# Ranking of a graph's edges by source, moved from the preparation into the first layer's loop, one column a group

## The chip, the cores and the metric

The kernel runs on one core of one Trainium2 chip. The metric is device time in microseconds (us) of one execution. The core's engines are named as in the profile: PE (TensorE, the matmuls; PEld its weight loads), DVE (VectorE), ACT (ScalarE), POOL (GpSimd, which also issues every indirect DMA), SP (SyncE, which here only issues direct DMAs). Each engine executes its own instructions in order; engines wait for each other on semaphores.

## The reference

Two layers of a graph network on 100,000 nodes of 128 features with 125,000 edges (12,500 random pairs in both directions, and a loop at every node), sorted by destination:

```
edge_index = jnp.stack([src, dst])
h = jnp.maximum(_layernorm(x, axis=-1), 0.0)
x = x + _L0_gnn_ref(h, edge_index, ...)   # relu([x_dst, x_src - x_dst] W1 + b1) W2 + b2, maximum per destination
h = jnp.maximum(_layernorm(x, axis=-1), 0.0)
x = x + _L1_gnn_ref(h, src, dst, ...)     # means over incoming and over outgoing edges, then a GRU cell
```

The first layer needs the edges grouped by destination only. The second needs them grouped by destination and by source.

## The kernel before

Nodes are worked in 261 groups of 384 (`GROUP`, three tiles of 128). The program has three stages that do work, one after the other, with a barrier of all engines between them.

**Preparation, `prepare_sorted` (L575).** The edges lie as 128 partitions of 992 columns. DVE drops the loops and packs the others to the left, so that some 200 to 240 columns a partition stay. Two products are made. For the destinations: the runs of a group are fetched by six indirect DMAs into `pieces`, and a chain of DVE operations (L1000 to L1020) turns them into `in_lists` and `resets` in DRAM. For the sources: each edge gets a rank within its source's group, and is scattered to the row `group * 128 + rank` of `lists_src` in DRAM. The ranking goes column by column in a run-time loop of 15 turns of 16 columns (`RING` x `PART`): DVE compares the column's group numbers with 0 to 261 (`B`, L961), PE multiplies with a triangular matrix and adds to running counts in PSUM (three matmuls a column, L808, L813, L817), DVE picks each edge's rank out of PSUM (L966) and makes positions (L980 to L983), and POOL issues one indirect scatter a column (L773). Behind the loop the list is read back (`filled`), turned into row numbers (`row_i`, L1031 to L1033) and stored as `rows_src`. In the program the destinations' chain L1000 to L1020 stands behind the ranking loop on DVE.

**Kernels that are skipped.** Between the preparation and the first layer stand three blocks for unsorted or unusual inputs; each loads a flag and jumps over itself.

**First layer, `layer_max_sorted` (L2070).** One software-pipelined loop over the groups, written by `fixed_loop` (L85): 24 groups written out, then four turns of 56 groups, then 13 groups and the drain. Each engine has a list of stages with a lag; in step n it does stage s for group n minus the lag. The lists set the order of the work:

```
POOL: gather (lag 2: two indirect DMAs, L2214), gathered_rows (4: two tensor_scalars, L2223), carried (9: q_rows, L2230)
PE:   turn_rows (5), results (7), messages (6), mlp (5), turn_gains (6)
DVE:  add_x (8), scales (4), shifts (4), statistics1 (8), one_hot (6), statistics (3), run_maximum (6), gains (6), averages (3)
ACT:  deviation (4), gains_turned (7), hidden (6), columns (5), normalize (4), normalize1 (9)
```

A chain goes round every step: DVE `averages` (L2374) release ACT `deviation` (L2245), behind which ACT does `gains_turned` (L2267), which releases PE `results` (L2319 to L2325), behind which PE does `messages` (L2308), for which DVE `run_maximum` (L2395) waits before `gains` and the next `averages`. POOL's `carried` waits for ACT's `normalize1` (L2274).

**Second layer, `layer_gru_sparse`.** It reads `rows_src`, `lists_src`, `in_lists` and what the first layer stored (`q_dram`, `h1_dram`).

Of the kernel before, what the change touches and what calls it, by code (L numbers as in the profile page):

```python
# [29 lines left out]
RMAX = bass.bass_isa.ReduceOp.max  # L30

# [74 lines left out]
def build(nc, n_nodes, n_edges, x, src, dst, weights, out):  # L106
# [19 lines left out]
    with ctx:  # L126
# [444 lines left out]
        layer_max_sorted(nc, locals())  # L571
# [3 lines left out]
def prepare_sorted(nc, env):  # L575
# [18 lines left out]
    with ExitStack() as ctx:  # L594
# [51 lines left out]
        entries = sb("entries", [P, COLS, 4], F16)  # L646
        place = sb("place", [P, COLS])
        iota_g = sb("iota_g", [P, GP], F16)
# [3 lines left out]
        filled = sb("filled", [P, G, 4], F16)  # L652
        list_i = sb("list_i", [P, G], I32)
        list_n = sb("list_n", [P, G])
        row_i = sb("row_i", [P, G, 2], I32)
        red = sb("red", [P, 8])
        kept = sb("kept", [P, 2])
        kept_i = sb("kept_i", [P, 4], I32)
# [7 lines left out]
        out_n = sb("out_n", [P, G])  # L666
        B = sb("B", [P, 4, GP], BF16)
        prod = sb("prod", [P, 4, G])
        kb = sb("kb", [P, RING, 2, PART // 2])
        pb = sb("pb", [P, RING, 2, PART // 2])  # L670
        rk = sb("rk", [P, RING, 2, PART // 2])
        full = sb("full", [P, RING, 2, PART // 2])
        pos = sb("pos", [P, RING, 2, PART // 2], I32)
        ent = sb("ent", [P, RING, 2, PART // 2, 4], F16)
        zero_b = sb("zero_b", [P, P], BF16)
        zero_g = sb("zero_g", [P, GP], BF16)
        rank_ps = [ps(f"rank{k}") for k in range(2)]
# [5 lines left out]
        s_kept, s_kmax, s_trips, s_fill, s_runs, s_span, s_in = (sem(q) for q in ("kept", "kept_max", "trips", "cleared", "runs_ready", "spans", "in_counts"))  # L683
        s_start, s_before, s_at, s_first, s_turned, s_run_at = (sem(q) for q in ("row_starts", "rows_before", "rows_found", "runs_found", "runs_turned", "run_numbers"))
        s_stored, s_pieces, s_lists = (sem(q) for q in ("runs_stored", "runs_gathered", "in_lists_ready"))
        s_zero, s_oh, s_rank, s_read, s_last, s_pos, s_chain = (sem(q) for q in ("sums_cleared", "onehot", "ranks", "read", "sums_final", "positions", "columns"))
        s_scat = [sem(f"scattered{h}") for h in range(RING)]
        s_out, s_go, s_filled, s_rows = sem("edges_out"), sem("go"), sem("lists_filled"), sem("rows_ready")
# [4 lines left out]
        def _(sp):  # L693
# [10 lines left out]
            sp.wait_ge(s_trips, 1)  # L704
            trips = sp.value_load(kept_i[0:1, 1:2], min_val=1, max_val=MAX_TRIPS)
# [10 lines left out]
            for h in range(RING):  # L716
                sp.wait_ge(s_scat[h], trips * (PART * 16))
                sp.sem_inc(s_go, 1)
            sp.dma_start(filled[:, :, :], lists[1][0:G * P, :].rearrange("(p g) e -> p g e", p=P)).then_inc(s_filled, 16)
            sp.wait_ge(s_rows, 1)  # L720
            sp.dma_start(rows_dram[1].rearrange("(p g) i -> p g i", p=P), row_i[:, :, :]).then_inc(s_out, 16)
            sp.wait_ge(s_out, 16 + 32 * ((WHOLE > 0) + (LEFT > 0)))
# [3 lines left out]
        def _(pool):  # L726
# [9 lines left out]
            G_.iota(iota_g[:, :], pattern=[[1, GP]], base=0, channel_multiplier=0, allow_small_or_imprecise_dtypes=True).then_inc(s_const, 1)  # L736
            G_.iota(iota_gf[:, :], pattern=[[1, G]], base=0, channel_multiplier=0, allow_small_or_imprecise_dtypes=True).then_inc(s_const, 1)
            G_.iota(iota_s[:, :], pattern=[[1, SPAN]], base=0, channel_multiplier=0, allow_small_or_imprecise_dtypes=True).then_inc(s_const, 1)
            G_.iota(list_i[:, :], pattern=[[1, G]], base=0, channel_multiplier=G).then_inc(s_const, 1)
# [3 lines left out]
            G_.memset(zero_b[:, :], 0.0).then_inc(s_const, 1)  # L743
            pool.wait_ge(s_const, 13)
# [10 lines left out]
            pool.wait_ge(s_trips, 1)  # L755
            trips = pool.value_load(kept_i[0:1, 1:2], min_val=1, max_val=MAX_TRIPS)
            pool.wait_ge(s_fill, 16)
            pool.sem_inc(s_go, 1)
# [8 lines left out]
            with pool.Fori(0, trips) as i:  # L767
                for h in range(RING):
                    pool.wait_ge(s_pos, RING * i + h + 1)
                    pool.sem_inc(s_go, 1)  # L770
                    for k in range(2):
                        for u in range(PART // 2):
                            G_.indirect_dma_start(  # L773
                                out=lists[1][:, :], out_offset=bass.IndirectOffsetOnAxis(ap=pos[:, h, k, u:u + 1], axis=0),
                                in_=ent[:, h, k, u, :], in_offset=None,
                                bounds_check=G * P - 1, oob_is_err=False).then_inc(s_scat[h], 16)

        @block.tensor
        def _(pe):
            T = nc.tensor  # L780
            N = RING * PART
            pe.wait_ge(s_const, 17)
# [16 lines left out]
            mm.then_inc(s_turned, 1)  # L799
            pe.wait_ge(s_trips, 1)  # L800
            trips = pe.value_load(kept_i[0:1, 1:2], min_val=1, max_val=MAX_TRIPS)
            pe.wait_ge(s_zero, 1)
            for k in range(2):
                T.matmul(rank_ps[k][:, 0:G], zero_b[:, :], zero_g[:, 0:G], start=True, stop=False, skip_group_check=True)

# [23 lines left out]
        def _(v):  # L829
# [127 lines left out]
            def onehot(q, i):  # L957
                h, u, k = q // PART, q % PART // 2, q % 2
                if q >= 4:
                    v.wait_ge(s_last, i * N + q - 3)  # L960
# [1959 lines left out]
```

## Time and profile before

| | |
|---|---|
| median of 3 runs | 3286.92 us (3286.53 to 3290.49) |
| the profiled execution | 3292.27 us, span 3290.3 us |
| busy over the span | PE 86%, DVE 87%, POOL 74%, ACT 62% |
| preparation, to the first weight load of the first layer | 0 to 467.4 us |
| first layer, first weight load to last store issued | 467.4 to 1667.3 us |
| second layer, from its first weight load | 1675.6 to 3290.3 us |

Busy shares over the whole span mix three stages with different limits; what one stage costs has to be read from that stage alone. An engine's idle time is listed with what released it; "issue" there means that nothing shown in the profile was waited for.

### The profile page before, as it was taken

Reading aid. Unit: us, or ns where it says so; the run is one execution under the profiler, and the core shown is the slowest. Engines: PE = TensorE matmul, PEld = TensorE weight load, DVE = VectorE, ACT = ScalarE, POOL = GpSimd, SP = SyncE. Lnnn points to the kernel's source line nnn. Section 1 sums busy time; section 2 is a strip of 40 time slices with the busy share of each in tenths; the row PEclk is TensorE's granted clock in tenths of the full one; section 3 lists DMA queues with packets and bytes.
Section 4 is the critical chain, followed back from the end, with each engine's and each line's share of the span. In section 5 each row is a group of like instructions: output and inputs, shape, how many; then the busy total and the mean of one; then the engine's idle time right before and its main releaser. Section 6 shows DMA issues by size and latency. Waiting matters only on the chain. (4 is left out here: it accounts for less than half of the span.)

```text
span 3290.3 us, 82422 instructions
## 1 busy us (share of the span) xinstructions
PE 2823.5 (86%) x17489; PEld 1809.0 (55%) x17489; DVE 2864.6 (87%) x11028; ACT 2049.6 (62%) x4445; POOL 2446.0 (74%) x2888
## 2 busy tenths in 40 slices
PE   1355529999999999999939999999999999999998
PEld 0122217777777777777725555555555555555554
DVE  8866649998899899899959999999999999999998
ACT  0000009988999899899926666666666666666665
POOL 1477748888888788788838777777777777777774
PEclk9855559999999999999969999999999999999999
DMA  0000015555555555555626666666656666566564
GB/s 22 13 1 1 1 49 165 181 177 174 175 179 182 167 180 181 169 180 182 183 72 168 166 168 167 167 164 165 166 167 167 166 162 167 167 167 166 162 168 124
DMA packets 551493, 472.74 MB, mean 144 GB/s; under 512 B 255762, under 2 KB 524833, under 8 KB 551176
## 3 DMA queue, kind: packets, MB, share of 16 engines
q1 hardware_dynamic: 493128, 365.94, 38.4%
q0 software_dynamic: 58048, 103.50, 11.8%
q14 instruction: 232, 1.90, 0.2%
q8 instruction: 85, 1.39, 0.2%
HBM read 313.07 MB, written 156.06 MB: 143 GB/s over the span
## 5 line engine op out<-in xcount | busy, mean ns | idle before, releaser
L2597 POOL DMA_INDIRECT s_rows<-h_dram,s_idx x1044 | 996.2, 954 | 293.2 <-issue 255.6
L2214 POOL DMA_INDIRECT m_xg<-in_x_dram,m_lst x522 | 508.0, 973 | 138.5 <-issue 80.0
L2717 PE MATMUL sp_g<-s_wb,s_hT 128*128 128x512 f16 x2349 | 608.7, 379 | 0.0
L2730 PE MATMUL sp_g<-s_proj,s_onehot 128*128 128x384 f16 x3132 | 594.1, 326 | 0.0
L2730 PEld LDWEIGHTS sp_g<-s_proj,s_onehot 128*128 128x128 f16 x3132 | 306.3, 98 | 172.0
L2705 PE MATMUL sp_p<-s_wq,s_dT 128*128 128x384 f16 x1566 | 344.6, 329 | 45.1 <-DVE s_proj L2840 19.1
L2644 ACT ACTIVATE s_ru<-sp_g,s_unscale 128x768 f32<-128x768 f32 x261 | 235.2, 901 | 189.8 <-PE sp_g L2730 188.4
L2274 ACT ACTIVATE m_h1s<-m_x1s,m_nm,m_rs 128x128 f32<-128x128 f32 x783 | 328.0, 488 | 2.0 <-DVE m_nm L2388 2.0
L2251 ACT ACTIVATE m_h<-m_x,m_nm,m_rs 128x128 f32<-128x128 f32 x783 | 328.4, 493 | 0.5 <-DVE m_nm L2388 0.5
L2245 ACT ACT_TABLE_LOAD x1 | 1.3, 1283 | 482.0 <-DVE m_mv L2374 482.0
L773 POOL DMA_INDIRECT lists_src<-p_ent,p_pos x240 | 237.7, 990 | 79.6 <-issue 69.2
L2717 PEld LDWEIGHTS sp_g<-s_wb,s_hT 128*128 128x128 f16 x2349 | 208.6, 98 | 158.5 <-issue 0.8
L2294 PE MATMUL mp_t<-ident_f,m_h 128*128 128x128 f32 x1305 | 199.9, 285 | 109.1 <-ACT m_h L2251 60.2
L2230 POOL TENSOR_TENSOR m_q_rows<-m_x1s,m_h1s 128x384 f32<-128x384 f32 x261 | 259.9, 996 | 44.1 <-ACT m_h1s L2274 32.7
L2648 ACT ACTIVATE sp_g<-s_pre,s_unscale 128x384 f32<-128x384 f32 x261 | 152.6, 584 | 205.6 <-DVE s_pre L2858 204.9
L2301 PE MATMUL mp_h<-m_hT,m_w1a 128*128 128x512 f32 x522 | 268.4, 596 | 0.8 <-ACT m_hT L2257 0.8
L2633 ACT ACTIVATE s_proj<-sp_p,s_share 127x384 f16<-127x384 f32 x261 | 151.7, 581 | 174.3 <-PE sp_p L2705 174.3
L2605 POOL TENSOR_TENSOR s_diff<-s_rows 128x256 f32<-128x256 f32 x261 | 193.2, 740 | 80.2 <-DVE s_split L2834 71.7
L2223 POOL TENSOR_SCALAR m_h<-m_xg,m_rs,m_nm 128x128 f32<-128x128 f32 x522 | 229.6, 449 | 15.5 <-DVE m_nm L2388 3.6
L2705 PEld LDWEIGHTS sp_p<-s_wq,s_dT 128*128 128x128 f16 x1566 | 111.2, 97 | 226.7 <-DVE s_proj L2840 125.5
L2294 PEld LDWEIGHTS mp_t<-ident_f,m_h 128*128 128x128 f32 x1305 | 140.5, 142 | 156.7 <-issue 86.8
L2325 PE MATMUL mp_x<-m_gain_rows,m_onehot 128*128 128x128 f32 x1566 | 219.1, 276 | 0.0
(288 smaller groups left out, 6984.0 us busy)
## 6 DMA issues: line engine op xcount, KB each, us to landing
m_x<-in_x_dram SPq DMA_DIRECT2D x261, 192.0 KB, 3.1
h_dram<-m_h1s SPq DMA_DIRECT2D x261, 192.0 KB
q_dram<-m_q_rows SPq DMA_DIRECT2D x261, 192.0 KB
s_h_rows<-h_dram SPq DMA_DIRECT2D x261, 192.0 KB
s_q_rows<-q_dram SPq DMA_DIRECT2D x261, 192.0 KB
out_dram<-s_out_rows SPq DMA_DIRECT2D x261, 192.0 KB
s_erow<-lists_src SPq DMA_DIRECT2D x261, 128.0 KB
m_reset<-resets SPq DMA_DIRECT2D x261, 64.0 KB
```

What stands on the lines that cost most here:

```text
L773: G_.indirect_dma_start(out=lists[1][:, :], out_offset=bass.IndirectOffsetOnAxis(ap=pos[:, h, k, u:u + 1], axis=0), in_=ent[:, h, k, u, :] ...
L2214: G_.indirect_dma_start(out=xg[:, st.slot(4), q, :], out_offset=None, in_=x[:, :], in_offset=bass.IndirectOffsetOnAxis(ap=lst[:, st.slot(U ...
L2230: G_.tensor_tensor(q_rows[:, st.slot(4), :], x1s[:, st.slot(4), :], h1s[:, st.slot(4), :], ALU.add).then_inc(S["q"], 1)
L2251: A.activation(h[:, st.slot(2), q, :], x3[:, st.slot(UN), q, :], ACT.Identity, bias=nm[:, st.slot(4), q:q + 1], scale=rs[:, st.slot(4), q: ...
L2274: A.activation(h1s[:, st.slot(4), q * D:(q + 1) * D], x1s[:, st.slot(4), q * D:(q + 1) * D], ACT.Relu, bias=nm[:, st.slot(4, -NEXT), 5 + q ...
L2294: mm = T.transpose(ps_t[:, column * P:(column + 1) * P], h[:, st.slot(2), q, :], ident_f[:, :])
L2301: T.matmul(ps_h[:, 0:4 * P], w1a[:, :], hT[:, s2, 0:4 * P], start=True, stop=True)
L2597: G_.indirect_dma_start(out=rows[:, s4, q, :], out_offset=None, in_=h1_dram[0:G * GROUP, :], in_offset=bass.IndirectOffsetOnAxis(ap=idx[:, ...
L2644: A.activation(ru[:, st.slot(2), :, :], ps_g[st.slot(2)][:, :, 0:2 * D], ACT.Sigmoid, scale=unscale[:, :]).then_inc(S["ru"], 1)
L2705: mm = T.matmul(ps_p[:, 0:H3], dT[:, s2, (2 * k + of) * P:(2 * k + of + 1) * P], wq[:, w, k, :], start=(q == 0), stop=(q == 2))
L2717: T.matmul(bank[:, t, :], hT[:, st.slot(4), of, t * P:(t + 1) * P], wb[:, w, :], start=(q == 0), stop=False, skip_group_check=True)
L2730: mm = T.matmul(ps_g[s2][:, t, 0:H3], onehot[:, st.slot(4), k, t * P:(t + 1) * P], proj[:, s2, k, w, :], start=False, stop=(k == 1 and w = ...
```

## The change

The ranking loop, its read-back and its row numbers leave `prepare_sorted`. The preparation keeps only the first 261 columns of the group number, place and entry of each edge (`out_group`, `out_place`, `out_entry`). `layer_max_sorted` gets five new stages, on DVE, PE and POOL, that rank one column in each step, for the first 248 columns (`ranked_columns`); POOL issues one scatter a step. The two gathers and the two `gathered_rows` of a step stay on POOL. A partition that keeps more than 248 columns would send the program to the general kernels. The first layer now stands directly behind the preparation, and the blocks that are skipped stand behind it; it has semaphores of its own, which are cleared behind it. The read-back and the row numbers stand at its end.

```diff
@@ prepare_sorted: pool, tensor, vector, sync
-            with pool.Fori(0, trips) as i:
-                for h in range(RING):
-                    pool.wait_ge(s_pos, RING * i + h + 1)
...
-                            G_.indirect_dma_start(out=lists[1][:, :], ...).then_inc(s_scat[h], 16)
...
-            v.wait_ge(s_kmax, 1)
-            link(V.tensor_scalar(kept_i[:, 0:1], kept[:, 1:2], float(RING * PART - 1), None, ALU.add))
...
+            link(V.tensor_copy(out_group[:, :], quot[:, 0:G]))
+            link(V.tensor_scalar(out_place[:, :], quot[:, 0:G], float(P), None, ALU.mult))
+            halves_of(cur[:, 1, 0:G], out_entry[:, :, 0], out_entry[:, :, 1])
...
@@ layer_max_sorted
+                G_.iota(iota_g[:, :], pattern=[[1, GP]], ...).then_inc(S["const"], 1)
+                G_.iota(list_i[:, :], pattern=[[1, G]], ...).then_inc(S["const"], 1)
+                G_.memset(zero_b[:, :], 0.0).then_inc(S["const"], 1)
+                G_.memset(zero_g[:, :], 0.0).then_inc(S["const"], 1)
...
+                def scatter(st):
+                    after(pool, "slots", st)
+                    pool.wait_ge(S["entries"], st.i * (SPAN // BATCH) + st.c // BATCH + 1)
+                    G_.indirect_dma_start(out=out_lists[:, :], out_offset=...slot_i[:, st.slot(4), 0:1]...,
+                                          in_=entry[:, st.c // BATCH % 2, st.slot(BATCH), :], ...).then_inc(d_scat[st.slot(4)], 16)
-                fixed_loop(pool, G, [(2, gather), (4, gathered_rows), (9, carried)], SPAN)
+                fixed_loop(pool, G, [(2, gather), (4, gathered_rows), (3, scatter, REST), (9, carried)], SPAN)
...
+                def ranks(st):
+                    after(pe, "member", st)
+                    T.matmul(ps_r[:, 0:G], before[:, :], in_group[:, st.slot(4), 0:G], ...).then_inc(S["ranks"], 1)
+                def counts(st):
+                    after(pe, "read", st)
+                    T.matmul(ps_r[:, 0:G], not_before[:, :], in_group[:, st.slot(4), 0:G], ...).then_inc(S["last"], 1)
-                fixed_loop(pe, G, [(5, turn_rows), (7, results), (6, messages), (5, mlp), (6, turn_gains)], SPAN)
+                fixed_loop(pe, G, [(5, turn_rows), (7, results), (2, counts, REST), (1, ranks, REST), (6, messages), (5, mlp), (6, turn_gains)], SPAN)
...
+                def members(st):
+                    V.tensor_scalar(in_group[:, st.slot(4), :], iota_g[:, :], out_group[:, bass.ds(st.t, 1)], None, ALU.is_equal)...
+                def entries(st):
+                    if st.c % BATCH == 0:
+                        V.tensor_copy(entry[:, st.c // BATCH % 2, :, :], out_entry[:, bass.ds(st.t, BATCH), :])...
+                def read_ranks(st):
+                    after(v, "ranks", st)
+                    V.tensor_tensor_reduce(picked[:, st.slot(2), :], in_group[...], ps_r[:, 0:G], 1.0, 0.0, ALU.mult, ALU.add, rank[...])...
+                def slots(st):
+                    V.tensor_scalar(slot_i[:, st.slot(4), :], rank[:, st.slot(4), :], float(P - 1), out_place[:, bass.ds(st.t, 1)], ALU.min, ALU.add)...
-                fixed_loop(v, G, [(8, add_x), (4, scales, NEXT), (4, shifts, NEXT), (8, statistics1), (6, one_hot), (3, statistics), (6, run_maximum),
-                                  (6, gains), (3, averages, NEXT)], SPAN)
+                fixed_loop(v, G, [(8, add_x), (4, scales, NEXT), (4, shifts, NEXT), (8, statistics1), (0, members, REST), (6, one_hot),
+                                  (1, read_ranks, REST), (3, statistics), (6, run_maximum), (0, entries, REST), (6, gains), (2, slots, REST),
+                                  (3, averages, NEXT)], SPAN)
...
@@ layer_max_sorted, sync, behind its loop
+                sp.dma_start(filled[:, :, :], out_lists[0:G * P, :]...).then_inc(d_rows, 16)
+                sp.wait_ge(S["list_rows"], 1)
+                sp.dma_start(rows_dram[1]..., row_i[:, :, :]).then_inc(d_rows, 16)
+                sp.wait_ge(d_rows, 32)
```

On POOL, one step in the turns of the first layer's loop before (`m_xg` the gathered tiles, `m_h` the normalised rows, `m_q_rows` what `carried` makes):

```order
L2214 DMA m_xg<-in_x_dram,m_lst 128x128 x2
L2147 ISA
L2223 TENSOR_SCALAR m_h<-m_xg,m_rs,m_nm 128x128 x2
L2147 REGISTER_ALU
L2152 ISA
L2230 TENSOR_TENSOR m_q_rows<-m_x1s,m_h1s 128x384
```

and one step of the changed kernel:

```order
L2133 DMA m_xg<-in_x_dram,m_lst 128x128 x2
L2049 REGISTER_ALU
L2142 TENSOR_SCALAR m_h<-m_xg,m_rs,m_nm 128x128 x2
L2049 REGISTER_ALU
L2150 DMA lists_src<-m_entry,m_slot_i 32639744x4
L2049 REGISTER_ALU
L2054 ISA
L2158 TENSOR_TENSOR m_q_rows<-m_x1s,m_h1s 128x384
```

The scatter stands between the two `m_h` operations and `m_q_rows`, so every later POOL operation of the step and of all following steps stands behind it.

On DVE, the middle of a step before, from `one_hot` to `averages`:

```order
L2406 TENSOR_SCALAR m_onehot<-m_iota_loc,m_lst 128x384
L2364 BN_STATS m_stats<-m_x 128x6 x3
L2364 BN_STATS m_stats<-m_xg 128x6 x2
L2395 SCALAR_TENSOR_TENSOR m_runmax<-m_reset,mp_m 128x128
L2401 TENSOR_TENSOR m_gain<-m_runmax,mp_m 128x128
L2147 ISA
L2374 BN_AGGR m_mv<-m_stats 128x2 x8
```

and the same stretch of the changed kernel, which begins one stage earlier with `members` (`m_in_group`; `mp_r` is the PSUM tile of the running counts, `m_rank` the rank picked from it):

```order
L2302 TENSOR_SCALAR m_in_group<-m_iota_g,out_group 128x262
L2373 TENSOR_SCALAR m_onehot<-m_iota_loc,m_lst 128x384
L2314 ISA m_picked,m_rank<-m_in_group,mp_r 128x261
L2314 ISA m_rank 128x1
L2054 ISA
L2054 REGISTER_ALU
L2331 BN_STATS m_stats<-m_x 128x6 x3
L2331 BN_STATS m_stats<-m_xg 128x6 x2
L2362 SCALAR_TENSOR_TENSOR m_runmax<-m_reset,mp_m 128x128
L2368 TENSOR_TENSOR m_gain<-m_runmax,mp_m 128x128
L2321 REGISTER_ALU
L2321 TENSOR_SCALAR m_slot_i<-m_rank,out_place 128x1
```

DVE now takes something from PE twice a step: the ranks, ahead of the five `m_stats` operations, and the messages (`mp_m`) behind them as before.

On PE, the part of a step between `results` (`mp_x`) and `mlp` (`mp_h`) before:

```order
L2319 MATMUL mp_x<-m_b_wide,m_ones_p 128x384
L2322 MATMUL mp_x<-m_w,m_hid 128x128 x3
L2325 MATMUL mp_x<-m_gain_rows,m_onehot 128x128 x3
L2308 MATMUL mp_m<-m_hid,m_w 128x256
L2301 MATMUL mp_h<-m_hT,m_w1a 128x512
```

and in the changed kernel:

```order
L2259 MATMUL mp_x<-m_b_wide,m_ones_p 128x384
L2262 MATMUL mp_x<-m_w,m_hid 128x128 x3
L2265 MATMUL mp_x<-m_gain_rows,m_onehot 128x128 x3
L2226 MATMUL mp_r<-m_in_group,not_before 128x261
L2049 REGISTER_ALU
L2221 MATMUL mp_r<-m_in_group,before 128x261
L2248 MATMUL mp_m<-m_hid,m_w 128x256
```

The two ranking matmuls stand behind the seven of `results` and ahead of the messages.

## Rows read from the trace of the kernel before

**Rows 1.** Busy us by stage: PE, PEld, DVE, ACT, POOL; then TensorE's clock.

```profile
125.10:425.50 300.40, 179.53 (x722) 68.59 (x722) 190.78 (x1080) 0.00 (x0) 225.36 (x229) 0.59 0.02 1
...
498.00:1667.70 1169.70, 1095.98 (x6998) 871.01 (x6996) 1052.63 (x5718) 1048.01 (x2593) 977.37 (x1284) 0.99 0.58 176
```

**Rows 2.** Timeline of POOL, one step of the first layer: start, duration, [idle before].

```profile
673.88 1.00 POOL L2214 DMA_INDIRECT m_xg<-in_x_dram,m_lst  x1
675.19 0.94 POOL L2214 DMA_INDIRECT m_xg<-in_x_dram,m_lst  x1 [0.31 <-DMA q_dram<-m_q_rows]
676.18 0.88 POOL L2223 TENSOR_SCALAR m_h<-m_xg,m_rs,m_nm 128x128 f32<-128x128 f32 x2
677.03 0.99 POOL L2230 TENSOR_TENSOR m_q_rows<-m_x1s,m_h1s 128x384 f32<-128x384 f32 x1
678.18 1.00 POOL L2214 DMA_INDIRECT m_xg<-in_x_dram,m_lst  x1 [0.16 <-issue]
```

**Rows 3.** Instructions on m_x1s (ns, first and last start), and waits before them.

```profile
L2230 POOL TENSOR_TENSOR m_q_rows<-m_x1s,m_h1s x261: 984/995/1010, 506.6 to 1666.2; 128x384 f32<-128x384 f32 x131
...
  ACT m_h1s L2274: 32.7, 56
```

**Rows 4.** Timeline of all engines, from one add_x of the first layer to the next.

```profile
1003.42 0.52 DVE L2412 TENSOR_TENSOR m_x1s<-m_x,mp_x 128x384 f32<-128x384 f32 x1
...
1004.09 0.32 PE L2319 MATMUL mp_x<-m_b_wide,m_ones_p 96*128 96x384 bf16 x1
...
1005.49 0.66 DVE L2364 BATCH_NORM_STATS2 m_stats<-m_x 128x6 f32<-128x128 f32 x3
...
1005.59 0.60 PE L2308 MATMUL mp_m<-m_hid,m_w 128*128 128x256 f32 x2
...
1006.46 0.40 DVE L2395 TENSOR_TENSOR_SCAN m_runmax<-m_reset,mp_m 128x128 f32<-128x128 f32 x1
...
1007.77 0.52 DVE L2412 TENSOR_TENSOR m_x1s<-m_x,mp_x 128x384 f32<-128x384 f32 x1
```

**Rows 5.** Groups by line of the ranking loop, 125 to 425 us.

```profile
L773 POOL DMA_INDIRECT lists_src<-p_ent,p_pos x229 | 225.5, 985 | 76.3 <-issue 66.1 <-DVE p_pos L983 10.1
L966 DVE CUSTOM_DVE_ANT_0 p_prod<-p_B,pp_rank 128x261 f32<-128x261 bf16 x240 | 101.6, 423 | 10.8 <-PE pp_rank L808 10.8
```

**Rows 6.** Timeline of DVE within the ranking loop, start to start.

```profile
251.49 0.43 DVE L966 CUSTOM_DVE_ANT_0 p_prod<-p_B,pp_rank 128x261 f32<-128x261 bf16 x1
...
251.84 0.31 DVE L961 TENSOR_SCALAR p_B<-p_iota_g,p_kb 128x262 bf16<-128x262 f16 x1
252.06 0.15 DVE L980 TENSOR_SCALAR p_full<-p_rk 128x4 f32<-128x4 f32 x1
```

**Rows 7.** Timeline of the preparation: last fetch of pieces, and its end.

```profile
122.42 1.46 POOL L765 DMA_INDIRECT p_pieces<-in_runs,p_run_at  x1 [0.31 <-issue]
...
425.55 0.96 DVE L1000 TENSOR_TENSOR p_joined<-p_pieces 128x768 int32<-128x768 int32 x1
...
440.62 0.31 SPq L715 DMA_DIRECT2D resets<-p_reset_rows  x1
442.93 0.37 SPq L719 DMA_DIRECT2D p_filled<-lists_src  x1
...
446.84 0.36 SPq L721 DMA_DIRECT2D rows_src<-p_row_i  x1
467.36 0.35 SPq L2164 DMA_DIRECT2D m_w1a<-in_W_dram  x1
```

**Rows 8.** The six fetches of p_pieces: us from issue to landing.

```profile
DMA to landing us min/median/max: 2.8/3.4/3.8
```

**Rows 9.** Timeline, last store of the first layer and first load of the second.

```profile
1667.33 0.33 SPq L2191 DMA_DIRECT2D q_dram<-m_q_rows  x1
1675.62 0.34 SPq L2525 DMA_DIRECT2D s_w_in<-in_W_in_dram  x1
```

**Rows 10.** Busy time in the drain of the first layer (columns as in Rows 1).

```profile
1655.50:1659.50 4.00, 2.39 (x16) 1.80 (x16) 2.94 (x17) 2.18 (x6) 0.99 (x1) 1.00 0.35 122
```

More of the change, by code:

```diff
@@ L30, with ranked_columns @@
 RMAX = bass.bass_isa.ReduceOp.max
+def ranked_columns(groups):
+    turns = (groups - PEEL * UN) // (7 * UN)
+    return PEEL * UN + turns * 7 * UN if turns > 0 else groups
 def sizes(n_nodes, n_edges):
@@ L2084, in layer_max_sorted @@
     x, q_dram, h1_dram = (env[k] for k in ("x", "q_dram", "h1_dram"))
[L2085 removed]
+    ident_f, unfit_i, in_lists, resets = (env[k] for k in ("ident_f", "unfit_i", "in_lists", "resets"))
+    out_group, out_place, out_entry, other_i = (env[k] for k in ("out_group", "out_place", "out_entry", "other_i"))
+    before, not_before, out_lists, rows_dram = env["before"], env["not_before"], env["lists"][1], env["rows_dram"]
+    COLUMNS_OUT = ranked_columns(G)
+    REST = COLUMNS_OUT - G
+    GP = G + G % 2
+    BATCH = 4
     SPAN = 7 * UN
@@ L2129, in layer_max_sorted, with sem @@
         q_rows = sb("q_rows", [P, 4, GROUP])
+        iota_g = sb("iota_g", [P, GP], F16)
+        zero_b = sb("zero_b", [P, P], BF16)
+        zero_g = sb("zero_g", [P, GP], BF16)
+        in_group = sb("in_group", [P, 4, GP], BF16)
+        picked = sb("picked", [P, 2, G])
+        rank = sb("rank", [P, 4, 1])
+        slot_i = sb("slot_i", [P, 4, 1], I32)
+        entry = sb("entry", [P, 2, BATCH, 4], F16)
+        filled = sb("filled", [P, G, 4], F16)
+        list_i = sb("list_i", [P, G], I32)
+        list_n = sb("list_n", [P, G])
+        row_i = sb("row_i", [P, G, 2], I32)
+        out_n = sb("out_n", [P, G])
+        most = sb("most", [P, 2])
         ps_t = ps("t", 1024)
         ps_h = ps("h", 1024)
-        ps_m, ps_g, ps_x = (ps(q) for q in ("m", "g", "x"))
+        ps_m, ps_g, ps_x, ps_r = (ps(q) for q in ("m", "g", "x", "r"))
         names = ("weights const prep bn mv std rs h hg tn hT hidep hide msge scan gain scT gT oh "
                  "xp x1 bn1 h1 q go").split()
-        like = dict(xp="ext", gT="hi", q="O")
-        S = {q: env["named"](f"a_{like.get(q, q)}") for q in names}
-        d_lst, d_x, d_gat = ([env["named"](f"a_{q}{k}") for k in range(4)] for q in ("ent_in", "x_in", "gathered"))
-        d_rst = [env["named"](f"a_{q}") for q in ("sorted", "srt", "idx", "pe")]
-        d_q, d_h1 = ([env["named"](f"a_{q}{k}") for k in range(2)] for q in ("x1_out", "h1_out"))
+        names += "columns zero member ranks read last slots entries list_rows".split()
+        mine = []
+        def sem(name):
+            mine.append(nc.alloc_semaphore(name="m_" + name))
+            return mine[-1]
+        S = {q: sem(q) for q in names}
+        d_lst, d_rst, d_x, d_gat, d_scat = ([sem(f"{q}{k}") for k in range(4)] for q in ("list_in", "reset_in", "x_in", "gathered", "scattered"))
+        d_q, d_h1 = ([sem(f"{q}{k}") for k in range(2)] for q in ("x1_out", "h1_out"))
+        d_rows = sem("out_rows")
         block = ctx.enter_context(nc.Block())
```

231 lines of the change are left out of this document (81 added, 150 removed).

## The prediction

> **What bounds the kernel now.** Begin with the busy time by stage, because the share over the whole span mixes stages that have nothing in common. In the ranking loop (125 to 425 us) no engine is near full: POOL is busy 225 of 300 us, DVE 191, PE 180 at a clock of 0.59 (the lower of its two levels for most of the time), ACT nothing [rows 1]. In the first layer PE, DVE, ACT and POOL are all busy between 84% and 94% at a clock of 0.99 (the full 2.4 GHz) [rows 1]. So the change takes work out of a stage where it leaves engines idle and puts it into a stage where none has much to spare. The second layer is untouched.
>
> Which engine sets the step of the first layer is read from a timeline, not from shares. POOL's step runs from 673.88 to 678.18, which is 4.30 us, and it is closed: two gathers with about 0.3 between them, two `m_h` operations, `m_q_rows`, and 0.16 before the next gather [rows 2]. Nothing in it is a wait for another engine's data, since the 0.16 and 0.3 return in every step. DVE's round, from one `add_x` to the next, is 4.35 us in the step shown [rows 4]. The two limits lie side by side. Over the whole layer `m_q_rows` starts 261 times between 506.6 and 1666.2, so the mean step is 1159.6 / 260 = 4.46 us, 0.16 above POOL's closed step; POOL's waits for ACT's `m_h1s` make up 32.7 / 261 = 0.13 of that [rows 3].
>
> **What is taken away.** The destinations' chain starts at 425.55 in program order behind the ranking loop, although its input was there long before: the last fetch of pieces was issued at 122.42 and lands 3.4 us later (median of six), at 125.8 [rows 7, 8]. The chain now begins there, 299.7 us earlier. Behind its last store, issued at 440.62, the preparation also read the list back and stored `rows_src`, issued at 446.84 [rows 7]; that is another 6.2 us. Together 305.9 us go.
>
> **What is added outside the loop.** The read-back appears again behind the first layer. From issuing it (442.93) to issuing the store of the row numbers (446.84) took 3.9 us, and the store must land in either kernel [rows 7]; SP issues it behind the last `q_dram` store, so all 3.9 are on the path. The three blocks that are skipped move from one passage to the other: the first passage took 467.36 - 446.84 = 20.5 us, the second 1675.62 - 1667.33 = 8.3 [rows 7, 9], and their sum stays. New in it is one clearing of semaphores with a barrier: above nothing, below a whole second passage of 8.3; I take 2, since a clearing lies within the first passage already and that passage holds four blocks besides. At the head of the layer POOL makes four more small constants, before which no gather may start; they lie between nothing and four times the 0.99 of `m_q_rows`, the nearest POOL operation [rows 2]; I take 1.5, as each writes fewer elements. DVE's two extra operations there lie under the first gathers. Sum: 3.9 + 2 + 1.5 = 7.4. The fixed part is -305.9 + 7.4 = **-298.5 us**. It breaks even when a step with a column costs 298.5 / 248 = 1.20 us more than 4.46.
>
> **What a step costs more on POOL.** One scatter. In the ranking loop one took 0.985 us [rows 5]. Ahead of it, behind the `m_h` pair, I expect the 0.16 that an indirect DMA shows behind arithmetic; behind it the 0.05 from the end of a gather (676.13) to `m_h` (676.18) [rows 2]. `m_q_rows` now starts 0.03 before the `m_h` pair ends (677.03 against 677.06), which it can't do across the scatter. So 0.16 + 0.985 + 0.05 + 0.03 = 1.22, and POOL's closed step becomes 5.52. Behind the scatter are queued `m_q_rows`, for whose store SP waits, and all later gathers. The bounds: 0.985 alone below; above, the 0.31 that stands between two indirect DMAs [rows 2] in place of 0.16, which makes 1.37.
>
> Of the 0.16 between closed step and mean I keep half. The wait for `m_h1s` should mostly go, because `m_q_rows` is asked for 1.22 later in POOL's step; stalls where the loop turns remain. Mean step 5.52 + 0.08 = 5.60, which is 1.14 more than 4.46. For 248 columns: **+283 us**.
>
> **What it costs on DVE and PE.** This part is costed at nothing, because POOL's longer step covers it, and the cover is thin. Follow the round. PE's `results` begin 0.67 behind the start of `add_x` and its messages follow at 1005.59 [rows 4]. Two matmuls of 261 columns now come first, each no longer than the 0.32 of the one with 384 columns [rows 4]; between 0 and 0.64, I take 0.4 until the ranks are out, at 1005.99 on that clock. DVE reached the statistics at 1005.49 [rows 4]; `members` takes 0.22 from start to start [rows 6], so it arrives at 1005.71 and waits 0.28. Reading the ranks takes 0.35 from start to start [rows 6]. From the statistics to the next `add_x` took 2.28 [rows 4]; `slots` and a quarter of an `entries`, each about the 0.15 of a small operation [rows 6], add 0.19. The round is 1005.99 + 0.35 + 2.28 + 0.19 - 1003.42 = 5.39, which is 0.13 under POOL's 5.52. If nothing overlaps, it is 0.64, 0.43 and the same rest, 5.71. A wait that is late here is late next at `run_maximum`, the gains, and PE's `results` of the following step.
>
> At one place the Trainium skill speaks against the change. The row first: in the ranking loop 240 comparisons of the kind of `members` ran beside the scatters, and a scatter still took 0.985 [rows 5], like the 0.94 to 1.00 of a gather in the layer [rows 2]. The skill (DMA: Bandwidth & Descriptors, SWDGE vs HWDGE vs iDMA) says that GpSimd writes descriptor rings in SBUF while it makes an indirect DMA, and that VectorE shuts it out of that memory in its 2-port mode. By it each `members` could hold a scatter for its whole length; by the row it doesn't. That the last fetch of pieces took 1.46 beside long DVE operations [rows 7] agrees with the rule.
>
> **The sum.** 3292.3 (the profiled execution) - 298.5 + 283 = 3276.8. The median of the runs shown is 5.4 below that execution, so I predict **3271 us**, 0.5% faster.
>
> **The rivals.**
> - *DVE and PE set the step* (slower). `read_ranks` waits for PE ahead of the statistics, in the middle of the round. For it speaks that DVE's round is 4.35 already and that POOL is only 0.13 above it afterwards. It decides against the change from a mean step of 5.66. At the unlapped 5.71 with the 0.16 of now it is 5.87: 248 x 1.41 = 350, +51, 3338.
> - *The gap ahead of the scatter is the long one* (slower). 1.37 in place of 1.22: 248 x 0.15 = 37 more, 3308. Against it speaks that the scatter follows arithmetic.
> - *VectorE holds up the descriptors* (slower): each `members` adds its 0.31 [rows 6] to a scatter, 248 x 0.31 = 77 more, 3348. The 0.985 of the ranking loop speaks against it. This is what the Trainium skill's rule above (DMA: Bandwidth & Descriptors) would bring.
> - *Part of the scatter is free.* Its gaps vanish and all slack is used: 4.30 + 0.985 - 4.46 = 0.83, 205 us, 3193.
> - *TensorE's clock falls*, as PE has pauses of over a microsecond a step. PE's 1096 us over 261 groups are 4.2 a step [rows 1]; at half the clock the step is at least 8.4, some 3950 us. In the drain PE was busy 2.39 of 4.00 us and kept 1.00 [rows 10], so nearly excluded.
> - *The general path is taken*, if a partition kept more than 248 columns: excluded, as the ranking read 240 [rows 5].
>
> **Chances.** The measurement of this kernel can tell about 0.2%, 6.6 us. Forecast, a step of 0.95 to 1.18 more: 0.45, faster. Between 1.18 and 1.23, where gain and cost cancel: 0.15, same. DVE and PE set the step 0.22, long gap 0.07, held descriptors 0.04, clock 0.01: slower, 0.34 in all. Partly free: 0.06, faster. So faster 0.51, same 0.15, slower 0.34. The range from 3225 to 3335 stands for 0.95 to 1.39 more a step, from well inside the free case to just below the unlapped round; about 0.1 lies on either side. If it is faster, 3235 to 3280.
>
> **What will show it.** The weight load of the first layer at about 160 us or earlier (the skipped blocks come later). `m_q_rows` at a step of about 5.5 in timelines, a scatter near 0.99 with 0.16 ahead of it, POOL without waits, DVE waiting a quarter microsecond for `mp_r` each step. If instead POOL waits for `m_slot_i`, `m_rs` or `m_h1s`, DVE and PE set the step. A scatter above 1.2 means held descriptors. The prediction fails if the mean step lies above 5.66, or if the two passages sum to much more than 31 us.

## The result, and the profile after

| | before | after |
|---|---|---|
| median of 3 runs, us | 3286.92 | 3335.38 (3334.27 to 3338.54) |
| ratio after / before, 95% interval | | 1.0146 [1.0130, 1.0163] |
| profiled execution, its span, us | 3292.3, 3290.3 | 3338.54, 3336.8 |
| mean step of the first layer, us | 4.460 | 5.790 |

The changed kernel is 1.5% slower. The prediction was 0.5% faster, 3271 us, in a range up to 3335: the forecast has the wrong sign, and the time lies just outside. What happened is close to its first rival, DVE and PE setting the step at 3338.

The fixed part first. These are SP's rows of the changed kernel in the order of time (start, duration), the end of the preparation and the end of the first layer; they answer to [rows 7, 9].

```profile
138.78 0.57 SPq L697 DMA_DIRECT2D resets<-p_reset_rows  x1
142.65 0.37 SPq L2071 DMA_DIRECT2D m_w1a<-in_W_dram  x1
...
1697.69 0.33 SPq L2098 DMA_DIRECT2D q_dram<-m_q_rows  x1
1698.35 0.34 SPq L2104 DMA_DIRECT2D m_filled<-lists_src  x1
1702.28 0.33 SPq L2106 DMA_DIRECT2D rows_src<-m_row_i  x1
1723.58 0.34 SPq L2505 DMA_DIRECT2D s_w_in<-in_W_in_dram  x1
```

The first layer's first weight load comes 324.7 us earlier than at 467.36 [rows 7]. Reading the list back takes 3.93, as forecast. The two passages sum to 3.87 + 21.30 = 25.2, where 30.8 was forecast.

The mean step is read as before from `m_q_rows`: first and last start, 260 steps between them.

```profile
L2158 POOL TENSOR_TENSOR m_q_rows<-m_x1s,m_h1s x261: 985/1001/1017, 191.1 to 1696.6; 128x384 f32<-128x384 f32 x131
...
  ACT m_h1s L2202: 30.3, 58
```

(1696.6 - 191.1) / 260 = 5.790, 1.33 more than [rows 3]. Put on the 248 steps with a column this is 1.39 each, where 1.14 was forecast. The wait for `m_h1s`, of which most was to go, is still 30.3 us.

Next, one step of all engines in the changed kernel, from one `add_x` to the next, POOL's part and DVE's and PE's together. It answers to [rows 2] and [rows 4].

```profile
1002.42 0.52 DVE L2379 TENSOR_TENSOR m_x1s<-m_x,mp_x 128x384 f32<-128x384 f32 x1
...
1002.53 1.01 POOL L2158 TENSOR_TENSOR m_q_rows<-m_x1s,m_h1s 128x384 f32<-128x384 f32 x1
...
1003.08 0.32 PE L2259 MATMUL mp_x<-m_b_wide,m_ones_p 96*128 96x384 bf16 x1 [0.41 <-ACT m_gain_rows L2195]
...
1003.70 0.99 POOL L2133 DMA_INDIRECT m_xg<-in_x_dram,m_lst  x1 [0.16 <-DVE m_nm L2355]
...
1004.58 0.28 PE L2226 MATMUL mp_r<-m_in_group,not_before 128*128 128x261 bf16 x1
...
1004.69 0.28 PE L2221 MATMUL mp_r<-m_in_group,before 128*128 128x261 bf16 x1
...
1004.81 0.59 PE L2248 MATMUL mp_m<-m_hid,m_w 128*128 128x256 f32 x2
...
1005.16 0.43 DVE L2314 CUSTOM_DVE_ANT_0 m_picked<-m_in_group,mp_r 128x261 f32<-128x261 bf16 x1 [0.29 <-PE mp_r L2221]
...
1005.52 0.67 DVE L2331 BATCH_NORM_STATS2 m_stats<-m_x 128x6 f32<-128x128 f32 x3
...
1005.98 0.87 POOL L2142 TENSOR_SCALAR m_h<-m_xg,m_rs,m_nm 128x128 f32<-128x128 f32 x2
...
1007.02 1.04 POOL L2150 DMA_INDIRECT lists_src<-m_entry,m_slot_i  x1 [0.17 <-POOL m_h L2142]
...
1007.27 0.33 PE L2253 MATMUL mp_g<-ident_f,m_gain 128*128 128x128 f32 x1 [0.57 <-DVE m_gain L2368]
...
1008.04 0.52 DVE L2379 TENSOR_TENSOR m_x1s<-m_x,mp_x 128x384 f32<-128x384 f32 x1
1008.09 1.01 POOL L2158 TENSOR_TENSOR m_q_rows<-m_x1s,m_h1s 128x384 f32<-128x384 f32 x1
```

POOL's step is near the forecast: the scatter of 1.04 with 0.17 ahead of it, and 5.56 from one `m_q_rows` to the next, where 5.52 was worked out. But DVE's round is 5.62, not 5.39, and so 0.06 longer than POOL's: here POOL does not set the step. DVE arrives at the ranks and waits 0.29 for PE; PE in turn waits 0.57 for the gains, which stand behind the ranks on DVE. The changed kernel's waits from 200 to 1300 us say the same for most of the layer (us in total, times, longest):

```profile
PE mp_g L2253 <- DVE m_gain L2368: 128.2, 182, 2.0
...
DVE m_picked L2314 <- PE mp_r L2221: 92.9, 174, 2.2
...
PE mp_x L2259 <- ACT m_gain_rows L2195: 72.3, 178, 0.8
```

The step shown is a plain one. Every fourth step holds an `entries`, and many of these look like the following stretch of the changed kernel.

```profile
704.94 1.00 POOL L2158 TENSOR_TENSOR m_q_rows<-m_x1s,m_h1s 128x384 f32<-128x384 f32 x1
704.95 1.03 DVE L2308 COPY m_entry<-out_entry 128x16 f16 x1
...
705.90 0.27 DVE L2368 TENSOR_TENSOR m_gain<-m_runmax,mp_m 128x128 f32<-128x128 f32 x1
...
706.23 0.33 PE L2253 MATMUL mp_g<-ident_f,m_gain 128*128 128x128 f32 x1 [1.38 <-DVE m_gain L2368]
...
707.59 1.34 PE L2262 MATMUL mp_x<-m_w,m_hid 128*128 128x128 f32 x6
```

A copy of 16 numbers a partition takes 1.03 us and ends with POOL's addition. The gains behind it are late, PE stands still for 1.38, and then its six matmuls take 1.34, not the 0.83 of other steps. The busy times around it (PE, PEld, DVE, ACT, POOL; then TensorE's granted clock) show why the matmuls are slow:

```profile
704.00:707.40 3.40, 1.88 (x11) 1.08 (x10) 3.29 (x17) 1.23 (x5) 2.91 (x4) 1.00 0.24 76
707.40:710.20 2.80, 2.77 (x14) 2.70 (x15) 1.50 (x7) 2.80 (x7) 2.58 (x4) 0.56 0.76 231
710.20:713.70 3.50, 3.24 (x16) 2.31 (x14) 2.70 (x18) 0.72 (x2) 2.73 (x4) 0.86 0.04 7
713.70:719.35 5.65, 4.68 (x32) 3.59 (x30) 4.78 (x29) 4.03 (x10) 4.20 (x6) 1.00 0.44 140
```

After the pause the granted clock falls to 0.56, near the lower of its two levels (1.2 of 2.4 GHz), and it comes back within some 6 us. DVE's timeline, from `add_x` to `add_x` over 192 to 1643 us, sorts the steps so: 166 below 5.8 (mean 5.59), 21 from 5.8 to 6.1 (5.96), 32 from 6.1 to 6.5 (6.25, all of them with an `entries` above 0.5 us), 23 from 6.5 to 8 (6.95), and the four turns of the loop (9.45). In 18 of the 23 steps from 6.5 to 8 the granted clock is 0.74 to 0.77, and 16 of these stand right behind a step with a held copy, one that took above 0.5 us. By their lengths the 37 steps with a held copy are together some 26 us longer than as many plain ones, and the 16 slow ones behind them some 22 us.

### The profile page after: what moved, and what is told of

Read it like the earlier page. It is cut to its first block and busy times, and to the rows that moved or that the text cites. A ratio compares the mean times of both kernels' runs of the same rounds, so it can differ in the third digit from the quotient of the medians.

```text
span 3336.8 us, 83027 instructions
## 1 busy us (share of the span) xinstructions
PE 2776.1 (83%) x17264; PEld 1817.5 (54%) x17264; DVE 2895.9 (87%) x11001; ACT 2048.2 (61%) x4445; POOL 2490.2 (75%) x2897
## 3 DMA queue, kind: packets, MB, share of 16 engines
q8 instruction: 89, 1.46, 0.2%
## 5 line engine op out<-in xcount | busy, mean ns | idle before, releaser
L2173 ACT ACTIVATE m_std<-m_mv,m_eps 128x8 f32<-128x8 f32 x266 | 80.1, 301 | 457.1 <-DVE m_mv L2341 456.4
L2150 POOL DMA_INDIRECT lists_src<-m_entry,m_slot_i x248 | 256.2, 1033 | 54.2 <-issue 45.1
L2158 POOL TENSOR_TENSOR m_q_rows<-m_x1s,m_h1s 128x384 f32<-128x384 f32 x261 | 260.7, 999 | 44.3 <-ACT m_h1s L2202 30.3
L2142 POOL TENSOR_SCALAR m_h<-m_xg,m_rs,m_nm 128x128 f32<-128x128 f32 x522 | 260.4, 504 | 29.6 <-DVE m_nm L2355 18.9
L2585 POOL TENSOR_TENSOR s_diff<-s_rows 128x256 f32<-128x256 f32 x261 | 192.8, 739 | 81.5 <-DVE s_split L2814 73.2
L2685 PEld LDWEIGHTS sp_p<-s_wq,s_dT 128*128 128x128 f16 x1566 | 111.2, 97 | 226.1 <-DVE s_proj L2820 125.8
L2265 PE MATMUL mp_x<-m_gain_rows,m_onehot 128*128 128x128 f32 x1566 | 229.3, 285 | 0.0
L2262 PE MATMUL mp_x<-m_w,m_hid 128*128 128x128 f32 x1566 | 226.2, 282 | 0.0
L2253 PE MATMUL mp_g<-ident_f,m_gain 128*128 128x128 f32 x261 | 84.9, 325 | 168.9 <-DVE m_gain L2368 168.7
```

The lines of the kernel that those rows point to most:

```text
L2142: G_.tensor_scalar(h[:, st.slot(2), q, :], xg[:, st.slot(4), q - 3, :], rs[:, st.slot(4), q:q + 1], nm[:, st.slot(4), q:q + 1], ALU.mult, ...
L2158: G_.tensor_tensor(q_rows[:, st.slot(4), :], x1s[:, st.slot(4), :], h1s[:, st.slot(4), :], ALU.add).then_inc(S["q"], 1)
L2685: mm = T.matmul(ps_p[:, 0:H3], dT[:, s2, (2 * k + of) * P:(2 * k + of + 1) * P], wq[:, w, k, :], start=(q == 0), stop=(q == 2))
```

## The experiments

The theory: the round through DVE and PE sets the step, because `read_ranks` waits for PE in the middle of it, ahead of the statistics and the gains, and because `entries` is held beside POOL's `m_q_rows`. The rival: POOL's step with the scatter sets it, and the other waits lie beside it. Mean steps are worked out as above, from the first and last start of `m_q_rows`.

**What each part costs alone.** Three kernels leave parts of the ranking out. No ranking at all:

```diff
-POOL: (3, scatter, REST)   PE: (2, counts, REST), (1, ranks, REST)
-DVE:  (0, members, REST), (1, read_ranks, REST), (0, entries, REST), (2, slots, REST)
```

> The changed kernel with no ranking anywhere: all six stages are left out of the first layer, and the source lists stay empty. It measures the fixed part by itself. Both theories: the step of 4.46 us of the kernel before returns, and the time is that kernel's less the 298.5 us of the prediction's fixed part, about 2988 us (2978 to 2998).

Measured 2979.8 us (one run; span 2978.0), step (1337.2 - 182.1) / 260 = 4.443. That is 312.3 us of span less than before; 4.5 of it are the slightly shorter steps, so the fixed part is worth -307.8 where the prediction had -298.5.

Only the scatter, on constant rows:

```diff
-                    after(pool, "slots", st)
-                    pool.wait_ge(S["entries"], ...)
+                    landed(pool, d_scat, st, back=4)
-PE: counts, ranks   DVE: members, read_ranks, entries, slots
```

> The changed kernel with one scatter a step on GpSimd and nothing else of the ranking: no members, ranks, read-out, slots or entries; it stores constant entries in constant rows, so the lists hold no edges. Theory (the round through VectorE and TensorE makes 5.79 of a step that POOL alone would hold at 5.54): the mean step is 5.5 to 5.6 us and the run 3255 to 3275 us. Rival (the scatter itself costs POOL what was missed, 1.39 us a column): the mean step stays at 5.75 to 5.8 and the run near 3330.

Measured 3255.95 us (span 3254.2), step 5.479. The scatter on POOL alone costs 3254.2 - 2978.0 = 276.2 us, 1.114 a column. The prediction's +283 was right to 7 us. The mean step lies just under the 5.5 to 5.6 that was expected, because the steps at both ends hold no column: from 300 to 1450 us the median step, from one `add_x` to the next, is 5.55.

Everything but the scatter, and the waits for its landing with it:

```diff
-                    G_.indirect_dma_start(out=out_lists[:, :], ...).then_inc(d_scat[st.slot(4)], 16)
```

> The changed kernel without the scatter on GpSimd: members, ranks, read-out and slots are computed as before, but nothing is stored in the source lists (they stay empty, so the second layer works on empty lists). Theory (the round through VectorE and TensorE sets the step of 5.79 us): POOL's step falls back to 4.3, yet the mean step from one m_q_rows to the next stays at 5.4 to 5.8 us, so the first layer shortens by no more than 100 us of 1506. Rival (POOL's step with the scatter in it sets the step): the mean step falls to 4.5 to 4.7 us and the first layer to about 1190 us.

Measured 3297.09 us (span 3295.3), step 5.628. POOL's own work is back at that of before, and yet the step is 5.63: POOL now stands still ahead of `m_q_rows`, 226 times. These are the instructions on that tile and the idle time before them in the kernel without the scatter:

```profile
L2154 POOL TENSOR_TENSOR m_q_rows<-m_x1s,m_h1s x261: 981/993/1002, 189.5 to 1652.8; 128x384 f32<-128x384 f32 x131
...
  ACT m_h1s L2198: 275.8, 226
```

So the parts on DVE and PE cost 317.3 us by themselves, held copies among them, which is more than the scatter does, and the two together 358.8. The term that was costed at nothing is 358.8 - 276.2 = 82.6 us (79.4 with the median run of the changed kernel, whose span is 3333.6). The rival falls. The plain round is not the same here, though: its median from 300 to 1450 us is 5.53, where the changed kernel has 5.64. Nearly all of that lies between the start of the gains and that of the averages, 0.45 against 0.55, where `slots` has lost its wait for a scatter's landing.

**The entries.** Copied by ACT, which waits most of the time for DVE:

```diff
-DVE: ... (6, run_maximum), (0, entries, REST), (6, gains) ...
+ACT: ... (9, normalize1), (0, entries, REST)
+    A.activation(entry[...], out_entry[:, bass.ds(st.t, BATCH), :] ..., ACT.Identity).then_inc(S["entries"], 1)
```

> Only the copy of the entries, one in four steps, moves from VectorE to ScalarE, which waits for VectorE 1.7 us a step. Theory (a VectorE-TensorE round of 5.63 us sets the step, and the copy, held for about 1 us beside m_q_rows of GpSimd, lengthens every fourth step and brings on falls of the clock): 28 to 47 us faster than the changed kernel, 3288 to 3307 us. Rival (POOL sets the step, the copy lies under it): no change, 3329 to 3342 us.

Measured 3298.54 us, 1.0025 [1.0014, 1.0035] of before, step 5.620. The gain on the changed kernel, 36.8 us between the medians, lies within the theory's range. Of its steps from 191 to 1644 us, 224 lie below 5.8 and only one between 6.5 and 8. But the plain step stays: its median from 300 to 1450 us is 5.63, hardly below the changed kernel's 5.64 and above the 5.55 of the scatter alone. Moving the copy takes the stretched steps away and leaves the round.

Or left on DVE, but copied earlier, beside POOL's gathers:

```diff
-DVE: (6, one_hot), (1, read_ranks, REST), (3, statistics), (6, run_maximum), (0, entries, REST), (6, gains)
+DVE: (6, one_hot), (0, entries, REST), (1, read_ranks, REST), (3, statistics), (6, run_maximum), (6, gains)
```

> The changed kernel with the copy of the entries still on VectorE, but earlier in the step: behind one_hot, beside GpSimd's gathers, not beside m_q_rows. Theory (GpSimd's two-input addition holds the copy until it is done): every copy takes 0.14 to 0.25 us, none near 1.0, no fall of the clock in the plain steps, and the time is that of the copy moved to ScalarE, 3288 to 3306 us. Rival (the copy is long in itself, by its address that changes with the loop): copies of 0.7 us in the mean as before, 3325 to 3342 us.

Measured 3299.38 us, 1.0023 [1.0014, 1.0033], the same as on ACT. This is the copy in the changed kernel (min, median, max in ns):

```profile
L2308 DVE COPY m_entry<-out_entry x62: 143/944/1604, 157.8 to 1586.2; 128x16 f16 x56, 128x16 f16<-128x16 f16 x6
```

and this is the same copy, with the same address, in the kernel where it stands earlier:

```profile
L2308 DVE COPY m_entry<-out_entry x62: 150/196/392, 156.3 to 1536.8; 128x16 f16 x56, 128x16 f16<-128x16 f16 x6
```

The place makes its length, not the copy (26 of the 62 are above the 0.25 that was expected, nearly all of them 0.26; the longest is 0.39).

**The reading of the ranks.** Only moved behind the gains; the entries stay where the change put them:

```diff
-DVE: (6, one_hot), (1, read_ranks, REST), (3, statistics), (6, run_maximum), (0, entries, REST), (6, gains), (2, slots, REST)
+DVE: (6, one_hot), (3, statistics), (6, run_maximum), (0, entries, REST), (6, gains), (1, read_ranks, REST), (2, slots, REST)
```

> Only VectorE's order changes: read_ranks stands behind the gains in the step, not ahead of the statistics; the copy of the entries stays on VectorE. Theory (the wait for the ranks in the middle of the round makes the round longer than POOL's step): the wait of about 0.45 us a step goes, the round falls to about 5.2 us, POOL's step of 5.48 to 5.6 us takes over, and the time is 3258 to 3290 us. Rival (the wait is slack that another wait would fill, what was lost is the entries copy alone): 3325 to 3342 us.

Measured 3262.23 us, 0.9918 [0.9902, 0.9935] of before, step 5.497. This one move turns the slower kernel into a faster one, near the 3271 of the forecast. Its span of 3260.0 is 5.8 above that of the scatter alone: of the 82.6 us it takes back 76.8. DVE no longer waits for the ranks, as its longest waits from 200 to 1500 us show:

```profile
DVE m_rs L2351 <- issue: 45.7, 209, 0.6
DVE m_x1s L2379 <- issue: 11.9, 3, 4.2
```

Between the medians it is 73.2. It also frees most of the copies (median 0.203 us): DVE's step now stands otherwise against POOL's, and they begin beside `m_h`. Then both edits together, the entries on ACT and the late read:

> Both single edits together: the copy of the entries on ScalarE and read_ranks behind the gains. Theory: POOL's closed step with the scatter, 5.48 us as in the run with the scatter alone, is all that is left: 3253 to 3275 us, the prediction's 3271 within it. Rival (the round still sets the step once the copy is gone): no better than the copy moved alone, 3290 to 3302 us.

Measured 3261.69 us, 0.9916 [0.9900, 0.9933], step 5.492: no more than the late read alone. The gains of the two edits do not add up, because the late read frees the copies too and already brings the step to the 5.479 of the scatter alone. Taken one behind the other, the copies' move and then the late read are worth about 37 us each between the medians.

**Versions that shorten POOL's step.** First, two more orders on top of both edits, `counts` and `ranks` behind the MLP on PE and `gains_turned` first on ACT:

```diff
-PE:  (5, turn_rows), (7, results), (2, counts, REST), (1, ranks, REST), (6, messages), (5, mlp), (6, turn_gains)
+PE:  (5, turn_rows), (7, results), (6, messages), (5, mlp), (2, counts, REST), (1, ranks, REST), (6, turn_gains)
-ACT: (4, deviation, NEXT), (7, gains_turned), ...
+ACT: (7, gains_turned), (4, deviation, NEXT), ...
```

> The two edits together, and two more orders: on TensorE counts and ranks behind the MLP, just ahead of turn_gains, and on ScalarE gains_turned ahead of deviation. They shorten the round through TensorE, ScalarE and VectorE and nothing on POOL. Theory (POOL's step sets the time once the round is under 5.48): within 6 us of the kernel with the two edits alone, 3250 to 3272 us. Rival (the round is still what ends last): 15 to 60 us less than that kernel.

Measured 3306.58 us, 1.0052 [1.0035, 1.0069], step 5.652: both expectations missed, it is 45 us slower than without these orders. The waits of this kernel, 200 to 1600 us, name the reason:

```profile
PE mp_x L2266 <- DVE m_x1s L2380: 295.2, 236, 1.8
...
DVE m_picked L2315 <- PE mp_r L2228: 113.7, 227, 1.2
```

The ranks come out late now, behind the MLP, and DVE waits for them again; `slots`, `averages` and `add_x` queue behind that wait, and PE's next `results` wait for `add_x`. With one gathered tile moved to ACT on top of it:

```diff
-POOL: for q in range(3, 5): G_.tensor_scalar(h[:, ..., q, :], xg[...], ...)
+POOL: for q in range(4, 5): G_.tensor_scalar(h[:, ..., q, :], xg[...], ...)
+ACT:  A.activation(h[:, st.slot(2), 3, :], xg[:, st.slot(4), 0, :], ACT.Identity, ...)
```

> The kernel with all four order edits, and one of the two gathered tiles normalized on ScalarE in place of GpSimd. Theory (POOL sets the step of that kernel): POOL's step loses one m_h of 0.44 us and comes to about 5.05, the step is 5.05 to 5.25 us and the time 3140 to 3205 us, faster than both kernels. Rival (ScalarE with a fifth tile, or VectorE busy 4.7 us a step, ends last instead): a step above 5.35, 3230 to 3270 us.

Measured 3307.44 us, 1.0057 [1.0040, 1.0074], step 5.641. Both expectations missed here too. That one `m_h` less on POOL brings nothing shows that the round of that order holds the step, and not POOL.

The same tile on the kernel with the two edits alone:

> The kernel with the entries on ScalarE and read_ranks behind the gains, and one of the two gathered tiles normalized on ScalarE. Theory (POOL's step set that kernel's time): POOL's step falls to about 5.05, VectorE's round of 5.1 to 5.3 us comes next, 3160 to 3215 us. Rival (TensorE's results wait for gain_rows, which ScalarE makes behind its wait for the averages, and that round is already at POOL's 5.48): 3235 to 3262 us.

Measured 3175.32 us, 0.9645 [0.9628, 0.9662], step 5.168. Then `counts` and `ranks` moved ahead of `results`, where PE waits for `gain_rows` anyhow, and `gains_turned` first on ACT:

```diff
-PE:  (5, turn_rows), (7, results), (2, counts, REST), (1, ranks, REST), (6, messages), ...
+PE:  (5, turn_rows), (2, counts, REST), (1, ranks, REST), (7, results), (6, messages), ...
```

> As the kernel before it, with counts and ranks on TensorE ahead of the results (where TensorE waits for gain_rows) and gains_turned ahead of deviation on ScalarE. Theory (the earlier trial of orders lost because ranks stood behind the MLP, and VectorE waited 0.6 us a step for them): that wait is gone, the step is 5.1 to 5.25 us, 3155 to 3200 us. Rival (what lost there was gains_turned ahead of deviation): 3290 to 3310 us again.

Measured 3171.35 us, 0.9636 [0.9620, 0.9652], step 5.155. It is the fastest run here, 3.6% under the kernel before; it is not told apart from the one ahead of it. The trial behind the MLP lost by the place of the ranks, not by ACT's order. What sets the step in these two kernels was not followed. Last, `add_x` right behind the gains:

```diff
-DVE: (8, add_x), (4, scales, NEXT), ... (6, gains), (1, read_ranks, REST) ...
+DVE: (4, scales, NEXT), ... (6, gains), (7, add_x), (1, read_ranks, REST) ...
```

> As the kernel before it, with add_x on VectorE right behind the gains in the step of its own results, so that TensorE's next results do not wait for it at the head of the step. Theory (VectorE's own work of about 5.05 us a step is what is left): no more than 20 us less than the kernel before it. Rival (the wait of TensorE for add_x still closes the round): 20 to 60 us less.

Measured 3198.07 us, 0.9715 [0.9699, 0.9732], step 5.259: 27 us slower than the one ahead of it, which neither side expected. At the head of DVE's step `add_x` had covered ACT's `m_std`; without it, DVE waits there. The row is from this kernel's waits, 200 to 1600 us:

```profile
DVE m_rs L2356 <- ACT m_std L2175: 151.1, 255, 1.0
```

## Why the prediction was wrong, step by step

- **What bounds the kernel now.** POOL at 4.30 and DVE's round at 4.35 lie side by side [rows 2, 4]. This was right, and it was the warning: adding to both engines leaves the larger of two sums, and the forecast only took POOL's for certain.
- **The fixed part**, -298.5 against -307.8 measured. Right, but 9 us short: the destinations' chain begins at 123.90, not 125.8; the two passages sum to 25.2, not 30.8; the small rest was not followed up.
- **POOL's step**, +283 against 276.2 for the scatter alone. Right. The scatter took 1.033 us in the median, not 0.985, and the gap ahead of it 0.17, not 0.16. The closed step came to 5.55 in that kernel, not 5.52; the half of the slack that was kept (0.08) was not needed, as the wait for `m_h1s` did mostly go there (12.0 us).
- **"What it costs on DVE and PE. This part is costed at nothing, because POOL's longer step covers it."** This step failed; it measured 82.6 us, held copies included. The round was worked out as 5.39 and came to 5.62 in a plain step. Of the 0.23, 0.17 are in one number: "between 0 and 0.64, I take 0.4 until the ranks are out". From the start of `counts` (1004.58) to the start of the reading (1005.16) took 0.58, near the upper bound. The cover that was only 0.13 thin was gone, and a cover smaller than the uncertainty of what it covers should not have been priced at nothing.
- **`entries` at "a quarter of an `entries`, each about the 0.15 of a small operation".** Also failed. Alone it takes 0.143 to 0.2, beside `m_q_rows` about 1.0. Of the 246 steps counted, 37 held a copy above 0.5 us. Moving it alone took back 36.8 us between the medians (43.8 between the profiled spans), and with it the falls of the clock behind held copies.
- **"TensorE's clock falls ... nearly excluded".** The clock does fall in the changed kernel, behind held copies: 0.97 as the mean of 200 to 1300 us, 0.99 with the copy elsewhere. It falls for a few us at a time, so the run is nowhere near the 3950 us of that rival. But by the lengths of the steps the falls behind held copies make up some 22 of the 82.6 us, so a pause in the drain [rows 10] was too little to set them aside. No run measured them apart from the held copies.
- **The rival "DVE and PE set the step"** gave 3338 at a chance of 0.22, with the right mechanism: the wait of `read_ranks` ahead of the statistics. Its 1.41 a column stands against (5.790 - 4.460) x 260 / 248 = 1.39. But the size is in part luck: it came from a round of 5.71 without overlap and 0.16 of kept waits, where the plain step is 5.64 and the rest is held copies, the falls of the clock behind them and the turns of the loop. It deserved the larger chance.
- **"VectorE holds up the descriptors".** Not seen in the loop. In the changed kernel `members` runs beside a scatter only twice, and beside 180 gathers, which take 0.96 us in the mean, against 0.98 for the others; the scatter takes 1033 ns in the median there and in the kernel without any ranking on DVE. In the preparation it does show (the last section has the rows). In the loop the reverse was seen: all 37 held copies end 0.04 us behind the end of an `m_q_rows`. The Trainium skill (SBUF — State Buffer, Who interferes with whom) has both directions in one rule: of GpSimd and a VectorE operation that needs their shared port pair, the one that issues first gets it, and the other blocks for its whole length. The traces agree for the 21 copies that start behind `m_q_rows`, such as the one of 1.03 us that starts 0.01 behind it. The other 16 start up to 0.57 us ahead of it, 13 of them while the scatter still runs, and are held all the same.

The measured parts, each a difference of two spans, lead from one span to the other: 3290.3 - 312.3 + 276.2 + 82.6 = 3336.8.

## What to carry to other kernels

When two engines bound a loop within a few per cent of each other, cost a change on both, and price a "covered" part by the chance that its cover is too thin, with the upper bounds of its terms. In a step where every engine runs its list in order, place the reading of another engine's result behind whatever others are waiting for: here one entry moved in VectorE's list was worth 73 us of the 3335, about half of it because the copies of the entries came free by the same move. Cost a small VectorE operation by what GpSimd does at that time, not by its own length.

## What the runs showed of the hardware

- **GpSimd holds small VectorE operations, beside its addition and beside the later part of its scatter, and not only copies.** In the changed kernel the 11 copies of the entries that start in the first 0.33 us of a scatter take 0.14 to 0.16; the 13 that start 0.50 or more into it are held to the end of the `m_q_rows` behind it. This is the longest:

```profile
799.93 1.04 POOL L2150 DMA_INDIRECT lists_src<-m_entry,m_slot_i  x1 [0.17 <-issue]
...
800.43 1.60 DVE L2308 COPY m_entry<-out_entry 128x16 f16 x1
...
801.00 1.00 POOL L2158 TENSOR_TENSOR m_q_rows<-m_x1s,m_h1s 128x384 f32<-128x384 f32 x1
```

  With the scatter alone on POOL, `m_nm`, 128 x 8 numbers from two tiles in SBUF, starts some 0.43 us ahead of `m_q_rows`, beside the end of the scatter, in most steps, and ends with `m_q_rows`. Its group in that kernel, 200 to 1300 us (count, busy, mean ns, idle before):

```profile
L2357 DVE SCALAR_TENSOR_TENSOR m_nm<-m_mv,m_rs 128x8 f32<-128x8 f32 x196 | 252.8, 1290 | 6.8
```

  In the changed kernel the same operation takes 181 ns in the mean. There was slack for it, so that kernel's step is POOL's all the same.
- **GpSimd's indirect DMAs are longer beside long VectorE operations.** In the kernel before, the six fetches of `pieces` take 1.46 to 1.88 us, beside DVE operations of up to 1.27 us. In the changed kernel the first three take 1.62 to 1.88. Its preparation then has less to do on DVE, and the last two take 0.89 and 0.87, with one DVE operation of 0.48 beside the first of them and none beside the second:

```profile
120.58 0.89 POOL L736 DMA_INDIRECT p_pieces<-in_runs,p_run_at  x1 [0.30 <-issue]
121.77 0.87 POOL L736 DMA_INDIRECT p_pieces<-in_runs,p_run_at  x1 [0.31 <-issue]
```

- **TensorE's clock did not fall with every pause of that length.** In the kernel with the ranks behind the MLP, PE stood still for 1.25 us in the mean ahead of nearly every `results` (295.2 us, 236 times), and the granted clock from 200 to 1300 us was 0.99 (the third number from the end in the row of that kernel's busy time):

```profile
200.00:1300.00 1100.00, 847.00 (x5509) 669.76 (x5510) 917.89 (x4931) 794.33 (x1947) 943.28 (x1140) 0.99 0.46 138
```

  The changed kernel shows 0.97, and a fall behind one pause of 1.38:

```profile
200.00:1300.00 1100.00, 882.08 (x5363) 680.56 (x5363) 918.49 (x4857) 747.14 (x1850) 921.94 (x1111) 0.97 0.44 135
```

  Of the changed kernel's 37 steps with a held copy, 16 are followed by a step in which the granted clock falls and 21 are not. What makes the difference stays open.
